# Attention scores as fp32 products of four row tiles, with a PSUM bank per head pair, computed among the previous chunk's up tiles

**Profile.** How to read it: one execution, slowest core, us unless ns; L and a number is a source line. 1 busy time by engine, 2 the same in 40 slices (tenths; PEclk the granted TensorE clock), 3 DMA queues, 4 the chain that set the end, 5 groups by cost and what they waited for, 6 DMA issues and landing times.

```text
span 206.1 us, 3195 instructions
## 1 busy us (share of the span) xinstructions
PE 184.4 (89%) x1101; PEld 140.6 (68%) x1101; DVE 153.5 (74%) x301; ACT 115.8 (56%) x202; POOL 113.8 (55%) x145
## 2 busy tenths in 40 slices
PE   6766799889998899999997899999977989999992
PEld 3553685374677785786786766976766937867991
DVE  2669987978936997798759978779369965963724
ACT  3167364889678556847473466656681564236521
POOL 3432989914976786649166761175477720344700
PEclk9999589999999999999999999999999999999999
DMA  5987000000014000000000000000000000010002
GB/s 176 271 246 272 10 3 2 0 2 3 0 39 166 3 0 25 9 20 25 27 0 3 0 0 29 25 25 0 27 3 0 0 25 9 21 51 0 3 0 102
DMA packets 10009, 8.37 MB, mean 41 GB/s; under 512 B 3165, under 2 KB 9722, under 8 KB 9994
## 3 DMA queue, kind: packets, MB, share of 16 engines
q1 hardware_dynamic: 9538, 8.03, 12.1%
q10 hardware_dynamic: 456, 0.14, 0.4%
HBM read 6.07 MB, written 2.10 MB: 40 GB/s over the span
## 4 chain that ended last, share of the span: by engine, by line
PE 64%; DVE 21%; POOL 4%; issue 4%; DMA 3%; ACT 2%; SPq 0%; DVEq 0%; POOLq 0%
PE ps L1185 12%; PE ps L1165 7%; PE ps L1169 7%; PE ps L1139 5%; PE ps L1112 5%; DVE shifted L750 4%; PE ps L987 4%; PE ps L1102 4%; DVE row_max L757 4%; PE ps L1176 3%; DVE h_lo L795 3%; DMA wk_sb<-in_L_xattn_Wk 3%; PE ps L1122 3%; PE ps L1129 3%; PE ps L978 2%
## 5 line engine op out<-in xcount | busy, mean ns | idle before, releaser
L314 POOL TENSOR_TENSOR shifted<-shifted,row_max 128x512 f32<-128x512 f32 x32 | 36.0, 1131 | 10.5 <-DVE row_max L757 10.4
L795 DVE TENSOR_TENSOR h_lo<-wfc_sb,h_hi 128x512 fp32r<-128x512 f32 x32 | 23.6, 741 | 18.3 <-POOL h_hi L333 18.3
L1185 PE MATMUL ps<-wprojT,h_hi 128*128 128x288 f32 x128 | 35.5, 301 | 0.8 <-ACT wprojT L500 0.8
L333 POOL TENSOR_SCALAR h_hi<-wfc_sb 128x512 fp32r<-128x512 f32 x32 | 24.3, 767 | 21.3 <-ACT wfc_sb L636 21.1
L1185 PE MATMUL ps<-wprojT,h_lo 128*128 128x288 f32 x128 | 34.7, 295 | 0.0
L636 ACT ACTIVATE wfc_sb<-ps,bias_cols,wscale 128x512 f32<-128x512 f32 x32 | 24.2, 779 | 12.8 <-PE ps L1176 11.7
L451 ACT ACTIVATE probsT<-ps 128x512 f32<-128x512 f32 x32 | 18.9, 597 | 19.8 <-PE ps L1112 19.4
L1185 PEld LDWEIGHTS ps<-wprojT,h_hi 128*128 128x128 f32 x128 | 24.1, 188 | 1.1 <-ACT wprojT L500 1.0
L1102 PE MATMUL ps<-k_hi,qT 128*128 128x256 f32 x64 | 18.8, 318 | 6.8 <-DVE shifted L750 4.9
L1185 PEld LDWEIGHTS ps<-wprojT,h_lo 128*128 128x128 f32 x128 | 24.1, 188 | 0.1
L750 DVE TENSOR_TENSOR shifted<-ps,mask_neg 128x512 f32<-128x512 f32 x32 | 21.6, 685 | 2.7 <-PE ps L1102 2.2
(11 more groups left out here) (150 smaller groups left out, 379.0 us busy)
## 6 DMA issues: line engine op xcount, KB each, us to landing
wfc_sb<-in_L_ffn_W_fc SPq DMA_DIRECT2D x1, 1024.0 KB, 7.2
wproj_sb<-in_L_ffn_W_proj SPq DMA_DIRECT2D x1, 1024.0 KB, 8.1
wproj_sb<-in_x SPq DMA_DIRECT2D x2, 512.0 KB, 3.8
out<-x_front SPq DMA_DIRECT2D x8, 128.0 KB, 1.7
out<-wproj_sb SPq DMA_DIRECT2D x8, 128.0 KB, 1.7
x_front<-in_x SPq DMA_DIRECT2D x2, 256.0 KB, 3.6
x_front<-in_x SPq DMA_DIRECT2D x1, 512.0 KB, 4.6
wk_sb<-in_L_xattn_Wk SPq DMA_DIRECT2D x1, 256.0 KB, 6.4
```

What stands on the lines that cost most here:

```text
L314: nc.gpsimd.tensor_tensor(shifted[:, slot], shifted[:, slot], row_max[:, slot].unsqueeze(2).broadcast_to([P, HH, KC]), ALU.subtract)\
L333: nc.gpsimd.tensor_scalar(h_hi[:, f], hidden[:, f % HIDDEN_SLOTS], 1.0, 0.0, ALU.mult, ALU.add)\
L795: nc.vector.tensor_tensor(h_lo[:, f], hidden[:, f % HIDDEN_SLOTS], h_hi[:, f].bitcast(F32), ALU.subtract).then_inc(h_split, 1)
L1185: last = nc.tensor.matmul(dst[:, 0:DOWN], h[:, f, t * P:(t + 1) * P], wprojT[:, f], start=(f == 0 and n == 0), stop=(f == FC - 1 and n == ...
```

**Timings so far.**

| | before |
|---|---|
| median of 3 runs | 207.32 us (207.0 to 207.78) |
| span of the profiled execution | 206.1 us |
| TensorE matmul busy | 184.4 us, 89% |
| VectorE busy | 153.5 us, 74% |
| ScalarE busy | 115.8 us, 56% |
| GpSimd busy | 113.8 us, 55% |
| chain that ended last | PE 64%, DVE 21%, POOL 4%, issue 4%, DMA 3%, ACT 2% |

**Reference program.**

```python
# _layernorm over the last axis; tanh gates; NEG = -1e9; mask is 1 x 1 x 1024 x 64
def attention(query, key, value, mask):
    q, k, v = split_heads(query @ Wq + bq), split_heads(key @ Wk + bk), split_heads(value @ Wv + bv)
    scores = jnp.einsum('bhqd,bhkd->bhqk', q, k) / jnp.sqrt(16.0) + mask * NEG
    out = jnp.einsum('bhqk,bhkd->bhqd', jax.nn.softmax(scores, axis=-1), v)
    return out.transpose(0, 2, 1, 3).reshape(query.shape[0], -1, 256) @ Wo + bo

def qat_lora_linear(x, W, b, A, B):      # fake_quant_weight: 8 bits, one scale per tensor
    return x @ fake_quant_weight(W).T + b + 2.0 * (x @ A.T) @ B.T

x = x + jnp.tanh(g_xattn[0]) * attention(_layernorm(x), ctx, ctx, mask)
h = jax.nn.gelu(qat_lora_linear(_layernorm(x), W_fc, b_fc, A_fc, B_fc), approximate=False)
x = x + jnp.tanh(g_ffn[0]) * qat_lora_linear(h, W_proj, b_proj, A_proj, B_proj)
```

**Change tried.** Queries and keys are no longer split: both are plain fp32, and the keys lie in blocks of one head pair each. A unit is now one head pair by all 512 tokens. The eight units of a chunk are two groups of four; a group is 16 products of 32 rows by 128 columns, where the four row tiles write four banks (0 to 3). The scores, masks and maxima of the next chunk are issued among the up tiles, and all eight units have a slot of SBUF of their own. In the first chunk the copies of the normed input and of the queries are ScalarE's, the maxima are taken four at a time, and the rounding of the first weights follows all shifts on GpSimd. Banks are assigned anew.

```diff
@@ -18,36 +18,43 @@
 ROUNDER = 1.5 * 2.0**23
 LORA_SCALING = 2.0
 HIDDEN_SLOTS = 4
-SHIFT_SLOTS = 4
 EARLY = 2
 EXP_AND_LN = "natural_log_exp_and_others"
-UP_BANKS = (6, 5, 2, 3, 7, 4, 2, 5)
-TAIL_BANKS = (6, 0, 1, 2)
+SHIFT_BANKS = (7, 4)
+DOWN_BANKS = (5, 6)
+UP_BANKS = (7, 4, 5, 6, 7, 4, 5, 6)
 
 
 def bank_sequence(chunks):
 
+    def scores(c, m):
+        return [(("scores", c, m, r), r) for r in range(4)]
+
+    def shifts(c, units):
+        return [(("shiftT", c, u), SHIFT_BANKS[u % 2]) for u in units]
+
+    def values(c, m):
+        return [(("den", c, m), 2 * m), (("o", c, m), 2 * m + 1)]
+
     order = [("ctxT", 1), ("biasT", 0), (("first_xT", 0), 4), (("kT", 0), 2), (("first_xT", 1), 5), (("first_q", 0), 6),
-             (("first_q", 1), 7), (("kT", 1), 3), (("q", 0, 1), 5), ("aT", 4), ("bprojT", 6), (("bfcT", 0), 7),
-             (("bfcT", 1), 6), (("wmaxT", 0), 7), ("v", 5), (("wfcT", 0), 6), (("wfcT", 1), 7)]
+             (("first_q", 1), 7), (("kT", 1), 4)]
+    order += scores(0, 0) + [(("q", 0, 1), 5), ("aT", 6)] + scores(0, 1) + shifts(0, range(8))
+    order += [("bprojT", 5), (("bfcT", 0), 6), ("v", 5), (("bfcT", 1), 6), (("wmaxT", 0), 5)] + values(0, 0) + values(0, 1)
+    order += [(("wfcT", 0), 6), (("wfcT", 1), 5), (("wmaxT", 1), 6)]
     for c in range(chunks):
-        order += [(("scores", c, u), u % 2) for u in range(8)]
-        order += [(("shiftT", c, u), 2 + u % 2) for u in range(8)]
-        for m in range(2):
-            order += [(("den", c, m), 4), (("o", c, m), 5)]
         if c:
-            order += [(("down", c - 1, t), 6 + t % 2) for t in range(4)]
+            order += shifts(c, range(8)) + values(c, 0) + values(c, 1)
+            order += [(("down", c - 1, t), DOWN_BANKS[t % 2]) for t in range(4)]
         order += [(("proj", c, pair), pair) for pair in range(2)]
+        if c + 1 < chunks:
+            order += [(("xT", c + 1, k), SHIFT_BANKS[k]) for k in range(2)] + [(("q", c + 1, m), 2 + m) for m in range(2)]
+        order += [(("x2T", c, k), k) for k in range(2)] + [(("up", c, f), UP_BANKS[f]) for f in range(2)]
+        order += [(("lora1", c), 5)] + [(("up", c, f), UP_BANKS[f]) for f in range(2, 8)]
+        if c + 1 < chunks:
+            order += scores(c + 1, 0) + scores(c + 1, 1)
         if c == 0:
-            order += [(("wmaxT", 1), 3)]
-        if c + 1 < chunks:
-            order += [(("xT", c + 1, k), 4 + k) for k in range(2)]
-            order += [(("q", c + 1, m), 2 + m) for m in range(2)]
-        order += [(("x2T", c, k), k) for k in range(2)] + [(("lora1", c), 4)]
-        order += [(("up", c, f), UP_BANKS[f]) for f in range(8)]
-        if c == 0:
-            order += [(("wprojT", 0), 6), (("wprojT", 1), 3)]
-    return order + [(("down", chunks - 1, t), TAIL_BANKS[t]) for t in range(4)]
+            order += [(("wprojT", 0), 7), (("wprojT", 1), 4)]
...
+    UNITS = KD * PAIRS
...
-        kT = sb("kT", [P, QUADS, NB, KC])
-        kT_hi, kT_lo = sb("kT_hi", [P, QUADS, NB, KC], F32R), sb("kT_lo", [P, QUADS, NB, KC])
-        k_hi, k_lo = (sb(n, [P, NB, QUADS, 4, KC], F32R) for n in ("k_hi", "k_lo"))
+        k_blocks = sb("k_blocks", [P, NB, KD, 2, KC])
...
-        qT = sb("qT", [P, QUADS, N], F32R)
-        shifted = sb("shifted", [P, SHIFT_SLOTS, HH, KC])
-        row_max = sb("row_max", [P, SHIFT_SLOTS, HH])
+        qT = sb("qT", [P, KD, N])
+        shifted = sb("shifted", [P, UNITS, T, 2, KC])
+        row_max = sb("row_max", [P, UNITS, HH])
...
 
             def shift(c, u):
-                slot = u % SHIFT_SLOTS
                 pool.wait_ge(max_ready, nth(c, UNITS, u))
-                nc.gpsimd.tensor_tensor(shifted[:, slot], shifted[:, slot],
-                                        row_max[:, slot].unsqueeze(2).broadcast_to([P, HH, KC]), ALU.subtract)\
+                scores = shifted[:, u].rearrange("p t j k -> p (t j) k")
+                nc.gpsimd.tensor_tensor(scores, scores, row_max[:, u].unsqueeze(2).broadcast_to([P, HH, KC]), ALU.subtract)\
...
 
-            def first_keys_low(m):
-                pool.wait_ge(kT_split, 2 * (m + 1))
-                keys_low(0, slice(2 * m, 2 * m + 2))
-
-            first_keys_low(0)
             pool.wait_ge(mask_loaded, 16)
             nc.gpsimd.tensor_scalar(mask_neg[:], mask_neg[:], NEG, 0.0, ALU.mult, ALU.add).then_inc(mask_ready, 1)
-            first_keys_low(1)
+            lora_parts()
+            for u in range(UNITS):
+                shift(0, u)
...
-                for u in range(UNITS):
-                    shift(c, u)
-                    if c == 0 and u == 1:
-                        lora_parts()
-                    if c == 0 and u == 3:
-                        pool.wait_ge(rows_gated, 1)
-                        add_rows(c, bo_gated, x_bo_ready)
-                    if c == 0 and u == 5:
-                        round_weights(0, 0, wfc_halves[0], wfc_rounded, wfc_clipped)
...
                 if c == 0:
-                    round_weights(0, 1, wfc_halves[1], wfc_rounded, wfc_clipped)
-                if c == 1:
-                    keys_low(1, slice(0, QUADS))
+                    for half in range(2):
+                        round_weights(0, half, wfc_halves[half], wfc_rounded, wfc_clipped)
+                    pool.wait_ge(rows_gated, 1)
+                    add_rows(0, bo_gated, x_bo_ready)
...
                 for f in range(FC):
                     hidden_high(c, f)
+                    if c < LAST and f in (2, 4, 6):
+                        shift(c + 1, f // 2 - 1)
+                if c < LAST:
+                    for u in range(3, UNITS):
+                        shift(c + 1, u)
...
-            def queries_high(c, m):
+            def first_normed_transposed(half):
+                key = ("first_xT", half)
+                wait_full(act, key)
+                nc.scalar.activation(xnT[:, :, half * HALF:(half + 1) * HALF],
+                                     bank(key).rearrange("p (k n) -> p k n", k=KD), ACT.Copy).then_inc(freed(key), 1)
+
+            def queries_out(c, m):
                 key = ("q", c, m)
                 wait_full(act, key)
-                for g in (2 * m, 2 * m + 1):
-                    row = g % 2 * HP
-                    nc.scalar.activation(qT[0:HP, g], bank(key)[row:row + HP], ACT.Identity,
-                                         bias=bq_cols[row:row + HP, m:m + 1]).then_inc(qhi_ready, 1)
-
-            def first_queries_high(half):
+                nc.scalar.activation(qT[:, m], bank(key), ACT.Identity, bias=bq_cols[:, m:m + 1], scale=SCORE_SCALE)\
+                    .then_inc(freed(key), 1)
...
             def exponentials(c, u):
-                m, t = u // T, u % T
                 key = ("shiftT", c, u)
                 wait_full(act, key)
-                nc.scalar.activation(probsT[:, m, :, t * P:(t + 1) * P],
-                                     bank(key).rearrange("p (j n) -> p j n", j=PAIRS), ACT.Exp)\
-                    .then_inc(freed(key), 1)
+                nc.scalar.activation(probsT[:, u // PAIRS, u % PAIRS], bank(key), ACT.Exp).then_inc(freed(key), 1)
 
...
-            def queries_low(c, m):
-                key = ("q", c, m)
-                for g in (2 * m, 2 * m + 1):
-                    row = g % 2 * HP
-                    dve.wait_ge(qhi_ready, nth(c, QUADS, g) - 2)
-                    last = nc.vector.scalar_tensor_tensor(qT[HP:P, g], bank(key)[row:row + HP],
-                                                          bq_cols[row:row + HP, m:m + 1], qT[0:HP, g].bitcast(F32),
-                                                          ALU.add, ALU.subtract)
-                last.then_inc(freed(key), 1)
-
...
-                last.then_inc(freed(key), 1)
-
-            def first_normed_transposed(half):
-                key = ("first_xT", half)
+            def keys_out(m):
+                key = ("kT", m)
                 wait_full(dve, key)
+                for e, signal in enumerate((k_blocks_ready, freed(key))):
+                    nc.vector.scalar_tensor_tensor(k_blocks[:, e, m],
+                                                   bank(key)[:, e * KC:(e + 1) * KC].unsqueeze(1).broadcast_to([P, 2, KC]),
+                                                   bk_cols[:, m:m + 1], pair_rows[:].unsqueeze(2).broadcast_to([P, 2, KC]),
+                                                   ALU.add, ALU.mult).then_inc(signal, 1)
...
             def mask_scores(c, u):
-                slot = u % SHIFT_SLOTS
-                key = ("scores", c, u)
+                key = ("scores", c, u // PAIRS, u % PAIRS)
                 wait_full(dve, key)
-                if u >= SHIFT_SLOTS:
-                    wait_full(dve, ("shiftT", c, u - SHIFT_SLOTS))
-                nc.vector.tensor_tensor(shifted[:, slot], bank(key).rearrange("p (h k) -> p h k", h=HH),
-                                        mask_neg[:, c % C * T + u % T].unsqueeze(1).broadcast_to([P, HH, KC]), ALU.add)\
+                if c:
```

(191 more changed lines are left out.)

131 lines of the change are left out of this document (30 added, 101 removed).

**Outcome.** New time over old: 1.0146, so slower.

The changed kernel takes 212.55 us in the median of four runs (209.96 to 214.72), the kernel before 207.51 us. The ratio is 1.0146 (95% interval 1.0104 to 1.0188): slower by about 1.5%. That is less than the 2% from which the record calls a kernel slower, but clear of noise, and about 5% faster was forecast.

The account below looks back on a forecast made before the run. It took VectorE's chain between chunks, and VectorE and GpSimd in the first chunk, to set the pace. Scores 3.2, borders 4.8 and first chunk 2.0 sum to 10.0 us: 207.3 - 10.0 = 197.3 us, range 191 to 206.

Parts of the forecast that it names:

- Scores by row tiles: TensorE's scores per chunk: 32 fp32 products on four row tiles likely take 3.0 us against 3.8, saving 0.8, 3.2 in all.
- The rival in the prediction, no overlap: Scores on TensorE: row tiles don't overlap, the 32 products cost 8 us per chunk, 217.3 us in all; slower 0.11.
- Borders between chunks: TensorE's idle between chunks: moving masks and maxima among the up tiles saves 1.6 of 2.25 us, 4.8 for three borders.
- some 14 us: VectorE's queue of eight masks, four maxima and eight remainders: ends shortly after the up tiles, so a small wait stays.
- The first chunk: First chunk on VectorE and GpSimd: no key and query splitting, weight rounding behind all shifts, about 2.0 us saved.
- The placement among the up tiles: Masks and maxima, 0.70 and 0.69 us each, move among the up tiles; credited 1.6 us a border, 4.8 in all.

**Why the prediction was wrong.**

Forecast were 197.3 us (191 to 206) and faster with a chance of 0.84; the kernel became slower instead, 210.2 us on the repeated run against 207.7 us. The main cause of the outcome is the order of calls in the engines' queues, which the prediction's sum did not price, in two places of like size. First, VectorE's second feed-forward residual of a chunk was moved ahead of its second attention normalisation. The residual waits for TensorE's finished down product, the normalisation is what TensorE waits for next, and TensorE idles 1.58 us in each of chunks 1 to 3. In the kernel before, that edit alone cost 5.4 us (213.1 us); taken back in the changed kernel it shortened the chunks by 1.65, 1.7 and 1.85 us, 5.2 us together. Second, with the orders of the first chunk mended instead, the kernel took 204.3 us, 5.9 us less and already ahead of the kernel before. With both mended it takes 200.5 us.

Step by step:

- **Scores by row tiles, 3.2 us over four chunks (0.8 a chunk, 3.0 us for the 32 products).** Direction right, size too small: a group of 16 takes 1.10 to 1.17 us, 2.2 a chunk, so 1.6 are saved in each. The rival in the prediction, no overlap, is refuted: with all products on one row tile a group took 3.83 us at the same clock and the kernel 26.6 us more. By the Trainium skill, "TensorE: Matmul & The Clock Gate", section "Measured speedup vs the span model", four row tiles of 32 rows gave 3.07 times with 512 columns. The traces here come near it, with 3.3 times for fp32 and 128 columns.
- **The order of calls within VectorE's queue.** Not in the sum at all: the prediction priced what is added, removed and moved in bulk, and had no term for the two swapped lines. They ate all of the scores' 1.6 us a chunk, which is why the period stayed at 44.0 us.
- **Borders between chunks, 1.6 of 2.25 us idle for three borders, 4.8 us.** Wrong: nothing of it came. With the pair of calls put back and the first chunk mended, TensorE still waits 1.12 + 0.34 + 0.57 + 0.18 = 2.2 us there, and a chunk is shorter by 1.7 us, about the TensorE work that went. Two things refill the wait. The first down product takes the bank of the seventh up tile, free only after its GELU (1.12 us); with other banks that wait went and others of 1.16 and 1.13 us came. And low parts that meet a shift on GpSimd take up to 1.52 instead of 0.69 us: the mean rose from 741 to 1007 ns, over 32 tiles 8.5 us of VectorE time. The "some 14 us" of VectorE's queue come out only with about 0.7 us for each low part. With GpSimd's subtraction left out the mean is 740 ns and a chunk up to 1.25 us shorter. By the Trainium skill, "SBUF — State Buffer", section "Who interferes with whom", a VectorE operation with two SBUF inputs and a GpSimd operation that reads SBUF exclude each other. The trace agrees: the long low part ends 0.54 us after the shift beside it, and masks and maxima, with at most one SBUF input, stay at 0.67 to 0.69 us beside the same shifts.
- **The first chunk, 2.0 us faster.** Wrong in sign: its up product starts 1.1 us later. The prediction asked only for the work that VectorE and GpSimd lose, and took the weight rounding on GpSimd to be held by the shifts ahead of it. In the trace the shifts are done at 26.5 us and GpSimd then idles 9.28 us until VectorE's weight scale, placed behind a normalisation, arrives. All scores were ready early, but TensorE stood 1.88 us before a transpose whose bank VectorE frees behind all eight maxima, and 2.93 us before transposes of weights put ahead of the second output product, which then took 2.99 instead of 1.99 us at a granted clock of 0.63. With these orders mended the up product started 6.1 us earlier (4.8 us with the pair of calls put back as well). Which of the orders is worth how much stays open.
- **The end, not in the sum.** 1.0 us, for the most part a bank: the LoRA product of the last chunk shares it with the third up tile. With another bank the end was 0.9 us shorter in the trace.
- **The placement among the up tiles.** Needed, but no gain over the kernel before: with whole groups as the unit, scores, masks, maxima and shifts after the up tiles cost 15 to 24 us more than among them (the shifts alone 4.9 us). The prediction's 4.8 us were against the kernel before, whose smaller units had no need of it.

In sum, the span grew from 206.1 to 208.5 us: 1.1 us in the first chunk, 0.2 in the periods (1.6 a chunk saved, 1.6 a chunk lost to the pair), 1.0 at the end. With the orders and the pair mended the span is 198.5 us: 3.6 us less than before in the first chunk, 5.0 less in the periods, 1.0 more at the end. The whole kernel then takes 200.5 us, with one bank and the place of two shifts besides 197.9 us, ratio to the kernel before 0.952 (0.947 to 0.958). That this is close to the 197.3 us forecast is chance: the scores gave twice their term, the borders nothing, and the tuning is no part of the change.

**What to carry to other kernels.**

When a diff rewrites the queues of several engines, read each queue for swapped neighbours and ask of every call what it waits for and who waits for the one behind it: here two swapped lines cost 5.4 us and hid a real gain of about the same size. Do the same for every reused bank, by who frees it and what stands ahead of that in the freeing engine's queue. Before work goes into a gap on VectorE, price what it runs beside: an operation that takes 0.69 us alone took 1.52 us beside a GpSimd operation. And compare durations only at the same granted clock: the group on one row tile took 3.83 us at full clock and 4.46 us at 0.84.

**What the hardware showed that was not expected.**

- fp32 products by four row tiles overlap for the most part even at 128 columns: 1.17 us for a group against 3.83 us on one tile, both at full clock.
- The low part of a hidden tile (VectorE, two SBUF operands) was lengthened by 0.83 us by a GpSimd shift, while masks and maxima were not.
- The changed kernel takes 210.0 to 210.7 us or 214.4 to 214.7 us, and the two part in the first chunk, with TensorE's granted clock. In an execution of 214.7 us TensorE stood 4.15 us before the transpose of the held bank and then worked without a gap from 25.0 to 37.2 us at a granted clock of 0.50 to 0.52 (the 1.2 GHz level); its up product started at 57.84 us. In one of 210.4 us the idle time was split, 2.14 us before the first transpose of a unit and 1.88 us at the held bank; the clock was 0.70 from 24 to 30 us and full (2.4 GHz) from there to 42 us, and the up product started at 53.59 us. What selects one or the other was not shown.
